# A decoder layer on one core: value projection and feed-forward on 7 tiles of rows across batches instead of 8 batches of 100

## What was changed

`x1`, the rows of x, lies in 7 tiles of 112, 112, 112, 128, 112, 112, 112 rows instead of 8 of 100; the tile of 128 rows holds 64 rows of each half of the batches, and the layer norms ahead of attention and the scan handle it as two pieces. Attention still goes by batches of 100. The turned y of a batch (`yT_hi`, `yT_lo`) is written in two parts, the end of one tile and the beginning of the next; `xv` and the feed-forward go by tiles. `WHOLE` is 3: batch 2 is also multiplied as plain float32, in buffers of batch 0. Its attention stands ahead of the rounds; the rounds go from batch 3 to 6 with tiles 1 to 4. Transposes of batch 1's probabilities use banks 2 and 3.

```diff
+    NT = B - 1
+    ROWS = [(B * S - P) // (NT - 1)] * (NT - 1)
+    ROWS.insert(NT // 2, P)
+    START = [sum(ROWS[:t]) for t in range(NT + 1)]
+    PH, RT = P // 2, ROWS[0]
+    PIECES = [(t, 0, RT, START[t]) for t in range(HB - 1)] + [(HB - 1, 0, PH, START[HB - 1]), (HB - 1, PH, PH, 0)]
+    PIECES += [(t, 0, RT, START[t] - HC) for t in range(HB, NT)]
...
-    WHOLE = 2
+    WHOLE = 3
...
-        yT_hi = r_m.at("yT_hi", [P, KD, S], F32R)
-        yT_lo = r_m.at("yT_lo", [P, KD, S], F32R)
+        yT_hi = [r_m.at(f"yT_hi{i}", [P, KD, P], F32R) for i in range(2)]
+        yT_lo = [r_m.at(f"yT_lo{i}", [P, KD, P], F32R) for i in range(2)]
...
+        def y_parts(b):
+            cut = START[b] - b * S if b > 0 else 0
+            parts = []
+            if b > 0:
+                parts.append((b - 1, slice(ROWS[b - 1] - cut, ROWS[b - 1]), slice(0, cut)))
+            if b < NT:
+                parts.append((b, slice(0, S - cut), slice(cut, S)))
+            return parts
+
+        def p_bank(b, i):
+            return bank[2 + i] if b == 1 else bank[i]
...
# SyncE: x is loaded, for each half
-                sp.dma_start(x1[0:S, h * HB:(h + 1) * HB, :],
-                             x[h * HB:(h + 1) * HB].rearrange("b s d -> s b d")).then_inc(x_in[h], 16)
+                rows = x.rearrange("b s d -> (b s) d")
+                t0 = h * HB
+                full = rows[START[t0]:START[t0 + HB - 1], :].rearrange("(t p) d -> p t d", p=RT)
+                sp.dma_start(x1[0:RT, t0:t0 + HB - 1, :], full).then_inc(x_in[h], 16)
+                mid = rows[START[HB - 1]:HC, :] if h == 0 else rows[HC:START[HB], :]
+                sp.dma_start(x1[h * PH:(h + 1) * PH, HB - 1, :], mid).then_inc(x_in[h], 16)
...
# TensorE
-            def xv(b):
-                pe.wait_ge(yT_ready, b + 1)
+            def xv(t):
+                n, par = ROWS[t], t % 2
+                pe.wait_ge(yT_ready, 2 * t + 2)
                 for k in range(KD):
-                    mm = mm3(psY[0:S, :], yT_hi[:, k, :], yT_lo[:, k, :], wx_hi[:, k, :], wx_lo[:, k, :], k == 0, k == KD - 1)
+                    mm = mm3(psY[0:n, :], yT_hi[par][:, k, 0:n], yT_lo[par][:, k, 0:n], wx_hi[:, k, :], wx_lo[:, k, :],
+                             k == 0, k == KD - 1)
...
# TensorE, inside a round (both)
-                xv(b)
+                xv(b - 1)
...
# TensorE, ahead of the rounds
             scores(1, 0)
             turn_y(0)
             scores(1, 1)
+            scores(2, 0)
+            turn_p(1)
+            pv(1)
+            scores(2, 1, 0, KD // 2)
+            pe.wait_ge(yT_ready, 1)
+            turn_y(1)
+            scores(2, 1, KD // 2, KD)
             pe.wait_ge(wx_ready, 1)
             xv(0)
 
-            turn_p(1)
-            pv(1)
+            turn_p(2)
+            scores(3, 0)
+            pv(2)
             turn_q3(0, False)
-            gate_up(0, 0, first=True)
-            turn_y(1)
+            gate_up(0, 0)
+            turn_y(2)
             for c in range(1, NC):
-                gate_up(0, c, first=True)
-            scores(2, 0)
-            scores(2, 1)
+                gate_up(0, c)
+            scores(3, 1)
             xv(1)
             turn_hid(0, 0, bank[3])
-            pe.wait_ge(tern_ready, 3 * QC)
-            for b in range(2, B - 1):
-                both(b, b - 1)
+            for b in range(3, B - 1):
+                both(b, b - 2)
...
# VectorE: the add of the scan to x
-                v = x1[0:S, h * HB:(h + 1) * HB, cols_of(e)]
-                dve.scalar_tensor_tensor(v, bank[6 + e % 2][0:S, :].rearrange("s (b e) -> s b e", b=HB), 0.5, v,
-                                         ALU.mult, ALU.add).then_inc(x1_ready, 1)
+                bk = bank[6 + e % 2][:, :].rearrange("s (t e) -> s t e", t=HB)
+                for rows, t0, t1 in ((slice(0, RT), h * HB, h * HB + HB - 1), (slice(h * PH, (h + 1) * PH), HB - 1, HB)):
+                    v = x1[rows, t0:t1, cols_of(e)]
+                    done = dve.scalar_tensor_tensor(v, bk[rows, t0 - h * (HB - 1):t1 - h * (HB - 1), :], 0.5, v, ALU.mult, ALU.add)
+                done.then_inc(x1_ready, 1)
```

More of the change, by code:

```diff
@@ L30, in decoder_layer @@
     HC = HB * S
+    NT = B - 1
[3 more added lines that the diff above has]
+    PH, RT = P // 2, ROWS[0]
+    assert START[NT // 2] + PH == HC and all(START[t] < S * (t + 1) < START[t + 1] for t in range(NT))
+    PIECES = [(t, 0, RT, START[t]) for t in range(HB - 1)] + [(HB - 1, 0, PH, START[HB - 1]), (HB - 1, PH, PH, 0)]
+    PIECES += [(t, 0, RT, START[t] - HC) for t in range(HB, NT)]
     TT = (T + P - 1) // P
@@ L81, in decoder_layer @@
         smax0, smax, nmax, rsum, rinv = (col[0:S, i:i + 1] for i in range(5))
[L82 to L85, removed]
+        am, ra, s127, fac, cf0, hm, ha, hr, hsc = (col[:, i:i + 1] for i in range(5, 14))
+        sg, cf, fo = ([col[:, i:i + 1], col[:, i + 1:i + 2]] for i in (14, 16, 18))
+        hm4 = col[:, 20:20 + NC]
+        hm4_last = col[:, 20 + NC:20 + 2 * NC]
         mask_raw = maskbias[0:S, :].bitcast(I32)
@@ L342, in gu_bank @@
         def gu_bank(f, c):
-            if isinstance(f, int) and f == B - 1:
+            if f == NT - 1:
                 return ((bank[0], bank[1]), (bank[2], bank[4]), (bank[3], bank[5]), (bank[0], bank[1]))[c]
@@ L349, in h3_bank, with piece, turned @@
         def h3_bank(f):
-            return bank[0] if isinstance(f, int) and f == B - 1 else bank[2]
+            return bank[0] if f == NT - 1 else bank[2]
+        def piece(n):
+            t, r0, rows, c0 = PIECES[n % B]
+            return slice(r0, r0 + rows), t, slice(c0, c0 + rows)
+        def turned(n):
+            _, r0, rows, _ = PIECES[n % B]
+            w = r0 + rows
+            return bank[6 + n % 2][:, 0:KD * w].rearrange("p (k s) -> p k s", k=KD)[:, :, r0:w]
+        def y_parts(b):
[8 more added lines that the diff above has]
+            return bank[2 + i] if b == 1 else bank[i]
         def cols_of(e):
@@ L407, in store @@
                 sp.wait_ge(res_ready, f + 1)
-                sp.dma_start(out[f], res[f % 2][0:S, :]).then_inc(stored[f % 2], 16)
+                sp.dma_start(out.rearrange("b s d -> (b s) d")[START[f]:START[f + 1], :],
+                             res[f % 2][0:ROWS[f], :]).then_inc(stored[f % 2], 16)
             for par in range(2):
@@ L428, in _ @@
                 next_cols(b + 2, 0)
-                store(b - 2)
+                if b > 2:
+                    store(b - 3)
                 next_rows(b + 2)
                 next_cols(b + 2, 1)
-            for f in range(B - 4, B):
+            for f in range(B - 5, NT):
                 store(f)
             for par in range(2):
-                sp.wait_ge(stored[par], 16 * (HB + 1))
+                sp.wait_ge(stored[par], 16 * ((NT + 1 - par) // 2 + 1))
         @block.gpsimd
@@ L490, in _ @@
             ln_rstd(3, 1)
+            cols_lo(3, 0)
             ln3_rstd(0)
[L492 to L496, removed]
+            cols_lo(3, 1)
+            cols_lo(4, 0)
+            for b in range(3, B - 2):
+                ln3_rstd(b - 2)
                 rows_lo(b, b % 2)
@@ L578, in turn_scan @@
                     pe.wait_ge(x1_ready, j - 1)
-                for b in range(HB):
-                    t = pe.transpose(bk[0:S, cols_of(b)], scanT[:, e, b * S:(b + 1) * S], ident[:, :])
+                for i in range(HB):
+                    rows, _, cols = piece(h * HB + i)
+                    t = pe.transpose(bk[0:rows.stop, cols_of(i)], scanT[:, e, PH + cols.start - rows.start:PH + cols.stop], ident[:, :])
                 t.then_inc(scan_turned, 1)
@@ L726, in turn_q3, with gate_up @@
                     pe.wait_ge(hidT_ready, 2 * f)
+                elif f == 0:
+                    pe.wait_ge(yT_ready, 3)
                 for k in range(KD):
-                    t = pe.transpose(psTb[:, k * S:(k + 1) * S], q3i[0:S, cols_of(k)].bitcast(BF16), ident_b[0:S, 0:S])
+                    t = pe.transpose(psTb[:, k * n:(k + 1) * n], q3i[0:n, cols_of(k)].bitcast(BF16), ident_b[0:n, 0:n])
                 t.then_inc(q3_turned, 1)
-            def gate_up(f, c, first=False):
+            def gate_up(f, c):
+                n, first, last = ROWS[f], f == 0, f == NT - 1
                 if first and c == 0:
@@ L741, in gate_up @@
                     pe.wait_ge(up_copied, c)
-                for n, (w, done) in enumerate(((w_gate, gate_mm), (w_up, up_mm))):
-                    if c == 1 and n == 1 and not (first or last):
+                for i, (w, done) in enumerate(((w_gate, gate_mm), (w_up, up_mm))):
+                    if c == 1 and i == 1 and not (first or last):
                         pe.wait_ge(res_ready, f)
                     for k in range(KD):
-                        mm = pe.matmul(gu_bank(f, c)[n][0:S, :], h3T[:, k, :], w[:, k, c * 512:(c + 1) * 512],
+                        mm = pe.matmul(gu_bank(f, c)[i][0:n, :], h3T[:, k, 0:n], w[:, k, c * 512:(c + 1) * 512],
```

(123 more changed lines are left out.)

285 lines of the change are left out of this document (150 added, 135 removed).

## The program it belongs to

```python
# layer norm LN over the last axis; BitLinear: rows quantised to 8 bits, weights to -1, 0, 1
h = LN(x)                                            # gated scan along the rows of a batch
g, v, d = h @ Wg.T + bg, h @ Wv.T + bv, h @ Wd.T + bd
x_scan  = sigmoid(g) * tanh(v);  a = 0.001 + 0.998 * sigmoid(d)
x = x + scan(h_t = a_t * h_(t-1) + x_scan_t)
q = LN(x) @ Wq.T;  k = ctx @ Wk.T;  v = ctx @ Wv.T   # cross attention, per batch
x = x + softmax(where(mask == 0, -inf, q @ k.T / sqrt(512))) @ v
h = LN(x)                                            # feed-forward, inner size 2048
x = x + bitlinear(silu(bitlinear(h, w_gate)) * bitlinear(h, w_up), w_down)
```

## Baseline

| | |
|---|---|
| time, median of 3 | 319.03 us |
| the profiled execution's own time | 318.32 us |
| its span | 316.5 us |
| TensorE busy | 288.5 us, 91% |
| VectorE busy | 245.1 us, 77% |
| ScalarE busy | 154.1 us, 49% |
| GpSimd busy | 115.1 us, 36% |
| share of TensorE in the chain that ended last | 68% |
| granted TensorE clock | full in all slices |

### Its profile

The page is one execution under the profiler, slowest core; times in us unless marked ns, Lnnn a source line. Parts: engine busy times, 40 slices in busy tenths (PEclk is TensorE's granted clock), DMA queues, the critical chain, the costliest instruction groups (busy, mean ns, idle before and its releaser), DMA issues.

```text
span 316.5 us, 4317 instructions
## 1 busy us (share of the span) xinstructions
PE 288.5 (91%) x1558; PEld 214.4 (68%) x1558; DVE 245.1 (77%) x500; ACT 154.1 (49%) x237; POOL 115.1 (36%) x79
## 2 busy tenths in 40 slices
PE   0799999999998999897999989989989999988874
PEld 0379999999995955366657657747747757654542
DVE  0687789998785993897796897798699688647991
ACT  1247595824763442533843744644644743524521
POOL 1104470011010000802973684594494390800600
PEclk9999999999999999999999999999999999999999
DMA  6999971095099466008434344442641600000001
GB/s 164 381 339 326 383 312 68 1 320 213 9 365 324 135 236 187 3 0 279 104 112 176 111 119 122 160 120 75 207 121 50 231 27 2 0 26 1 3 0 52
DMA packets 23063, 46.38 MB, mean 147 GB/s; under 512 B 1230, under 2 KB 9422, under 8 KB 22018
## 3 DMA queue, kind: packets, MB, share of 16 engines
q1 hardware_dynamic: 23042, 46.11, 44.4%
HBM read 44.47 MB, written 1.64 MB: 146 GB/s over the span
## 4 chain that ended last, share of the span: by engine, by line
PE 68%; DVE 16%; issue 4%; DMA 4%; ACT 4%; POOL 2%; SPq 0%; DVEq 0%; ACTq 0%
PE bank L746 11%; PE bank L521 10%; PE bank L523 10%; PE bank L522 10%; PE bank L762 3%; PE bank L700 3%; PE psS L521 3%; PE psS L522 3%; PE psS L523 3%; PE psS L672 3%; DMA w_k<-in_Wk 3%; DVE q3i L1312 1%; PE bank L530 1%; DMA ctxT_raw<-in_ctx_cols 1%; DVE col L1300 1%
## 5 line engine op out<-in xcount | busy, mean ns | idle before, releaser
L475 POOL TENSOR_TENSOR ctx_lo<-ctx_raw,ctx_hi 128x1536 fp32r<-128x1536 f32 (+2 forms) x18 | 43.7, 2456 | 11.4 <-ACT ctx_hi L932 11.4
L468 POOL TENSOR_TENSOR ctxT_lo<-ctxT_raw,ctxT_hi 128x1448 fp32r<-128x1448 f32 (+1 forms) x12 | 39.2, 3271 | 21.4 <-ACT ctxT_hi L925 21.4
L978 ACT ACTIVATE tt<-bank,col 100x512 f32<-100x512 f32 x30 | 20.6, 687 | 31.3 <-PE bank L746 31.2
L746 PE MATMUL bank<-w_gate,h3T 128*100 128x512 bf16 x120 | 31.2, 383 | 4.3 <-DVE hid L1337 3.4
L746 PE MATMUL bank<-w_up,h3T 128*100 128x512 bf16 x120 | 30.8, 379 | 0.0
L762 PE MATMUL bank<-w_down,hidT 128*100 128x512 bf16 x128 | 29.1, 380 | 1.0 <-ACT hidT L994 1.0
L480 POOL TENSOR_TENSOR veps<-mv,eps 100x1 f32<-100x1 f32 x8 | 1.5, 190 | 72.9 <-DVE mv L1289 72.9
L746 PEld LDWEIGHTS bank<-w_gate,h3T 128*100 128x100 bf16 x120 | 13.9, 124 | 17.1 <-DVE hid L1337 6.0
L762 PEld LDWEIGHTS bank<-w_down,hidT 128*100 128x100 bf16 x128 | 15.3, 125 | 11.6 <-ACT hidT L994 1.6
L521 PE MATMUL bank<-hT_hi,w_lo 128*128 128x400 f32 x64 | 22.6, 352 | 0.0
L746 PEld LDWEIGHTS bank<-w_up,h3T 128*100 128x100 bf16 x120 | 15.0, 125 | 10.9
(11 more groups left out here) (199 smaller groups left out, 779.7 us busy)
## 6 DMA issues: line engine op xcount, KB each, us to landing
ctx_raw<-in_ctx_rows SPq DMA_DIRECT2D x7, 1280.0 KB
ctxT_raw<-in_ctx_cols SPq DMA_DIRECT2D x7, 724.0 KB, 4.8
ctxT_raw<-in_ctx_cols SPq DMA_DIRECT2D x7, 720.0 KB, 9.1
raw<-in_w_gateT SPq DMA_DIRECT2D x1, 4096.0 KB, 22.7
raw<-in_w_downT SPq DMA_DIRECT2D x1, 4096.0 KB, 14.6
w_down<-in_w_upT SPq DMA_DIRECT2D x2, 1024.0 KB, 20.1
raw_rest<-in_w_upT SPq DMA_DIRECT2D x2, 1024.0 KB, 22.8
x<-in_x SPq DMA_DIRECT2D x2, 800.0 KB
```

Source lines behind the costliest of these rows:

```text
L468: pool.tensor_tensor(ctxT_lo[:, :, t0:t1], ctxT_raw[:, :, t0:t1], as_f32(ctxT_hi[:, :, t0:t1]), ALU.subtract).then_inc(ctxT_ready[hf], 1)
L475: pool.tensor_tensor(ctx_lo[par][0:r, j0:j1, :], ctx_raw[par][0:r, j0:j1, :], as_f32(ctx_hi[0:r, j0:j1, :]), ALU.subtract).then_inc(ctx_re ...
L746: mm = pe.matmul(gu_bank(f, c)[n][0:S, :], h3T[:, k, :], w[:, k, c * 512:(c + 1) * 512], start=(k == 0), stop=(k == KD - 1))
L978: act.activation(tt[c % 2][0:S, :], gu_bank(f, c)[0][0:S, :], ACT.Tanh, scale=sg[par]).then_inc(t_ready, 1)
```

## On the chip

| | before | after |
|---|---|---|
| time, median | 318.92 us (4 runs) | 305.48 us (4 runs, 304.78 to 305.86) |
| the profiled execution's own time | 318.32 us | 305.39 us |
| its span | 316.5 us | 303.4 us |

What follows compares the result with a forecast made beforehand. TensorE was taken to bound the kernel where the change acts. 24.6 - 10.1 - 0.6 = 13.9 us less and 2.4 us back: 319.0 - 13.9 + 2.4 = 307.5 us, between 304.5 and 311.5.

Steps and rivals of the forecast that it cites:

- 24.6 us for the round: Steady rounds: seven tiles in place of eight make four rounds instead of five, 24.6 us gone.
- 10.7 us for the attention: Ahead of the rounds: the third batch's float32 attention costs 10.1 us, plus 0.57 us to turn its probabilities.
- That more rows in a tile cost next to nothing: Tile products: time follows the 512 weight columns streamed, not the 100, 112 or 128 rows yielded.
- The strongest way to the other side: VectorE in the rounds: time goes by rows, 13.4 us back, kernel 318.5 us; no separate chance given.
- the 2.4 us of the other terms: Costs set against the saving: second x transfer, copies and longer rows, split scan add, fourth batch's columns; 2.4 us together.
- That TensorE bounds the rounds: Steady rounds: TensorE, busy 23.6 of 24.6 us, bounds the kernel where the change acts.
- That float32 for the third batch is no gain in itself: Third batch's attention, ahead of the rounds: priced as a cost to TensorE in float32, 10.1 us like the first two.
- The term that failed: the start: Start of the kernel: a second transfer for x, issued ahead of the query weights, adds 0.39 us to the chain.
- The add of the scan in two parts: Scan, where TensorE is the limit: the add becomes two instructions eight times, perhaps 0.5 us more.
- Copies in two parts and longer turned rows: Four rounds: two-part copies of turned outputs and hidden rows 12 to 28 per cent longer cost 0.3 us each round.
- The low parts of the fourth batch's columns: Ahead of the rounds: the fourth batch's columns arrive about when their scores are due; 0.3 us allowed.

## Looking back

### Why the prediction was right, and which of its steps were not

**The main cause: one round fewer, and the third batch's attention for less than half of it.** The kernel went from 318.92 to 305.48 us. The rounds, each with one batch's attention and one tile's value projection and feed-forward, took 121.74 us when there were five, and 97.74 us now that there are four: 24.0 us less. The stretch ahead of the rounds, which now has the third batch's attention, grew from 37.20 to 48.97 us. Together that is 12.2 us of the 13.1 us by which the span fell (316.5 to 303.4). The forecast of 24.6 us for the round and 10.7 us for the attention came close, because it took the length of a whole round and the starts of the float32 attention that was already there. No run has seven tiles in the old order, or eight in the new one, so what the tile and what the new order are worth was not measured apart.

**That more rows in a tile cost next to nothing** was assumed and is shown. With only 100 rows of each of the seven tiles in the value projection and the feed-forward, the kernel took 305.65 us (303.4 us in the one run whose mean granted clock was 1.000) against 305.48, and its four rounds together were 0.6 us shorter. VectorE was busy 21.2 us in a round of 112 rows and in the one of 128 rows. The strongest way to the other side was that VectorE's time goes by rows, 13.4 us back and 318.5 us in all; nothing of it shows. (Its sum also left out the 2.4 us of the other terms; with them it is 320.9 us.)

**That TensorE bounds the rounds was wrong, though the sum did not suffer.** It was read from TensorE's 23.6 busy us of 24.6. With half of the down products left out, an estimated 1.8 us of TensorE per round, three of the four rounds kept their length (24.60, 24.68 and 23.48 us), and the four became 2.1 us shorter instead of 7.2; TensorE waited 1.3 us for the quantised rows instead. Only the first round, 2.06 us shorter, went by TensorE's work. The chain of the second round shows why: behind the value projection it runs for 11.2 us over VectorE to the hidden product, while TensorE's down products and scores run beside it and end at nearly the same time; then it runs for 13.4 us over TensorE. A round is a loop over both engines, balanced to within half a microsecond where the two branches meet. Doing the down products twice cost 22.5 us for 14.6 us of products, as it lengthens the loop, makes TensorE wait 1.96 us and then run at 1.2 GHz for about 3 us. The forecast held all the same, and not by luck: it subtracted the measured length of a whole round, and the change takes a tile's work off every engine. Whether less VectorE work alone would shorten a round was not tried. The Trainium skill, Perfetto Trace Analysis, section "Identifying the Most-Contended Engine", warns that busy time of the matmuls is no good measure of how near TensorE is to its limit. It gives another reason, which these runs don't test, but they agree in the result: at 96% busy, products could be left out of a round without shortening it.

**That float32 for the third batch is no gain in itself** was implied by its price and holds: made alone, in the old order, it took 320.12 us against 318.92 (ratio 1.002, 0.999 to 1.006). It does away with the high and low parts of that batch's context, which stood between its columns and its scores. Whether the new order would be as short with parts wasn't tried. The same run shows one thing more: with GpSimd idle, VectorE's subtraction for the low part of a query (`qs_lo`) took 0.57 us instead of 1.92. That subtraction lies on the chain of the steady rounds and takes 2.21 us there, just before TensorE waits 0.95 us for VectorE. So moving GpSimd's work away from it could be worth up to 0.95 us per round, an estimate that no run tests.

**The term that failed: the start.** 0.4 us were added for a second transfer of x; 2.15 us were gained. The first product waits for the first rows of the query and key weights, which stand behind x in the queue; it started at 10.06 us and now at 7.91. In the kernel before, loading x as 96 and 4 rows instead of 100 brought it to 9.11; in the changed kernel, loading 112 rows as 100 and 12 put it back to 9.14, from 7.91. Each of these two has one transfer more, which issues the weights 0.4 us later; so 1.0 to 1.4 us (0.95 + 0.4, less 0.3 for chance) and 0.8 us (1.23 - 0.4) hang on how many rows a transfer has. The Trainium skill, DMA: Bandwidth & Descriptors, section "Why a DMA increments its semaphore by 16 and not by 1", says that a transfer uses the largest number of DMA engines up to 16 that divides the slowest dimension on both of its sides, 10 for 100 partitions and 16 for 96. Worked out by that rule it is 16 for 112 and 10 for the 100 that were split off, an estimate; the two runs agree with that in their direction. Each of the two accounts for about 1 us of the 2.15 (0.95 and 1.23, the additional transfer included), and the other microsecond is not accounted for; some 0.3 us of it may be chance, the difference between two kernels with the same load of x.

**Smaller terms.** The add of the scan in two parts, transposes of 112 columns and what else changed up to the first product with the context cost 0.56 us (0.5 forecast). Copies in two parts and longer turned rows were to cost 1.2 us in the four rounds; they cost 0.6 us, and all of it hangs on the rows: with 100 rows of each tile, the copies still in two parts, the four rounds took 97.14 us, which is the old five (121.74) less one of 24.6. Ahead of the rounds 0.8 us more were lost than forecast. TensorE stands idle there for 0.92 us before the fourth batch's first scores. The profile names nothing that released it, but by the program these scores wait until ScalarE has copied the third batch's turned probabilities, and those copies fill this time (from 136.89 to 137.67 us; the scores start at 137.78). In the kernel before, the second batch had the same wait, 0.87 us. The low parts of the fourth batch's columns, for which 0.3 us had been allowed, were done at 135.9 us. So the missing term is the wait behind the turning of the probabilities, 0.9 us, which the price of 10.7 us left out.

Behind the rounds 0.7 us were lost for which nothing was allowed. With 100 rows of each tile that stretch took 46.65 us, of which 1.56 us are the lowered clock, so 45.1 us against 45.96: the loss hangs on the rows, an estimate. In part it is the turned hidden rows of the last two tiles, which ScalarE now copies in 0.93 us each half instead of 0.84. Taken together the forecast was 1.6 us of span too pessimistic: 2.5 us at the start, 0.6 us in the rounds, and 1.5 us the other way ahead of the rounds and behind them. These errors partly cancel; had the start cost the 0.4 us forecast for it, the kernel would have ended near 308.0 us.

### What to carry to other kernels

In a pipelined round like this one, an operation whose time follows the free dimension should have as many of the 128 rows as it can get, across batches if need be; price the round saved by its whole length, read from start to start. A share of 96% busy does not say that the engine sets the round: look whether the chain goes through the work in question, or leave some of it out and see whether the round shrinks. And look at the number of rows of the first transfers: those ahead of the first needed weights delay them, here by about 1 us.

### What the runs showed of the hardware that was not expected

- A transfer of x with 100 rows held back the weights behind it by 0.8 to 1.4 us, against the same rows of x in transfers of 96 and 4 or of 112.
- The same subtraction of VectorE (128x400) took 0.57 us with GpSimd idle and 1.92 to 2.25 us beside GpSimd's making of the low parts of the context.
- TensorE's granted clock fell to 0.50, which is 1.2 GHz, after it had stood idle for 1.96 us behind a stretch of added products; four products of 512 columns then took 1.6 us from start to start instead of 0.86. In the changed kernel's rounds it waits 0.9 us at the same place and keeps 1.00. In the run with 100 rows of each tile the clock also fell to 0.50 once behind the rounds, from about 290 us, a little after a wait of 1.55 us. The changed kernel has the same wait of 1.55 us at the same place and kept 1.00 behind it, so the wait alone does not decide it.
